# A transformer block on one core: six PSUM banks in one ring, exponentials in pairs, and the work ordered as separate streams

### What does this kernel compute?

```python
def _attn(q, k, v, scale):                       # four of these per image, D = 8
    w = softmax(einsum('bld,bmd->blm', q, k) / scale)
    return einsum('blm,bmd->bld', w, v)
h = concat([inter(ecg) + alpha * intra(ecg), inter(pcg) + gamma * intra(pcg)], -1)
h = concat([cls_tok, h], axis=1)                 # (8, 513, 128)
xn = layernorm(h)
logits = einsum('bhid,bhjd->bhij', heads(xn @ Wq) * SCALE + bias, heads(xn @ Wk))
h = h + einsum('bhij,bhjd->bhid', sigmoid(logits), heads(xn))
xf = layernorm(h)
p = softmax(xf @ Wr + br); vals, idx = top_k(p, 2)
h = h + sum_e cw_e * (relu(xf @ W1[e] + b1[e]) @ W2[e] + b2[e])
```

### Which lines change?

The banks W and T become one ring of six. A step that needs two banks (`exp`, and now `tanh`) takes a pair that starts at an even bank, skipping one if need be, and is signalled and read as a unit; `exp` becomes one instruction over two banks. `qshift` is folded into `shift`. The projections (PROJ) and the heads (HEADS) are two streams, each with a span and lengths of its own, and `weave` takes from the streams whichever next step is due first among those whose needs are already placed. The third expert share ends at tile 36 instead of 33. The setup's scratch bank S moves from T to Y.

```diff
-RING, XRING, TRING = 4, 8, 8
+RING, XRING, TRING, OUTS = 6, 8, 8, 4
-W_SLOTS = {"k": 1, ..., "exp": 2, "xT": 1, ...
+W_SLOTS = {"k": 1, ..., "exp": 2, "tanh": 2, "xT": 1, ...
+PROJ = parse("tk tq qp0 kp0 qp1 kp1 qp2 kp2 qp3 kp3")
 HEADS = parse("""
-    tk tq qp0 kp0 qp1 kp1 tanh0 tanh1 qp2 tanh2 av0 tanh3 kp2 tanh4 av1 tanh5 qp3 tanh6 av2 tanh7 kp3 tanh8 av3 at0 tanh9
-    tanh10 av4 tanh11 tanh12 av5 tanh13 tanh14 av6 tanh15 av7 at1
+    tanh0 tanh1 tanh2 use0 tanh3 tanh4 use1 tanh5 tanh6 use2 tanh7 tanh8 use3 at0 tanh9 tanh10 use4 tanh11 tanh12 use5
+    tanh13 tanh14 use6 tanh15 use7 at1
-SHARE = [0, 6, 12, 18, 24, 33]
+LENGTH = {...}
+LONG = {...}
+SPANS = {'proj': (-0.036, 0.492), 'heads': (0.205, 1.03), 'tokens': (0.03, 0.972), 'route': (1.06, 1.674), 'experts':
+         (0.052, 1.001), 'class': (-0.84, -0.1), 'last route': (0.127, 0.361), 'last gap': (-0.024, 0.517)}
+SHARE = [0, 6, 12, 18, 24, 36]
...
+def needs(k, i, n):
+    if k == "tanh":
+        return [("kp", i // 8 * 2 + i % 2, n)]
+    if k in ("qp", "kp") and n > 0:
+        return [("tanh", i // 2 * 8 + 6 + i % 2, n - 1)]
+    if k == "tk":
+        return [("xp", 0, n)] + [("mix", 0, n - 2)] * (n > 1)
+    if k == "at" and n > 0:
+        return [("mix", 0, n - 1)]
+    if k == "mix":
+        return [("at", 1, n)]
...
 def weave(*streams):
-    return [s for _, _, s in sorted(timed, key=lambda x: x[:2])]
+    while any(queues):
+        free = [q for q in queues if q and all(x in done for x in needs(*q[0][1]))]
+        s = min(free, key=lambda q: q[0][0]).pop(0)[1]
+        out.append(s)
+        done.add(s)
+    return out
...
-        streams.append((HEADS, b, b + 0.0, b + 1.03))
+        streams.append((PROJ, b, *span("proj", b)))
+        streams.append((HEADS, b, *span("heads", b)))
...
 def places():
+    for s in PLAN:
+        n = W_SLOTS.get(s[0], 0)
+        if n:
+            at += at % n
+            k = at % RING
+            count[k] += 1
+            first[s], ready[s], read[s], before[s] = k, len(ready) + 1, count[k], [x for x in last[k:k + n] if x]
+            last[k:k + n] = [(k, count[k])] * n
+            at += n
...
-        T = ctx.enter_context(nc.psum_tensor("T", [P, 2, L], F32))
-        S = T[:, 0, :]
+        S = Y
...
                 elif kind == "exp":
-                    for k in range(2):
-                        wait_full(act, s, k)
-                        a.activation(xe[:, (2 * pair + k) % XRING, :], W[:, slot(s, k), :], ACT.Exp
-                                     ).then_inc(w_read[slot(s, k)], 1)
+                    at = 2 * pair % XRING
+                    wait_full(act, s)
+                    a.activation(xe[:, at:at + 2, :], W[:, slot(s):slot(s) + 2, :], ACT.Exp).then_inc(w_read[slot(s)], 1)
...
                 elif kind == "tanh":
-                    wait(act, logits_in, pair + 1)
+                    wait_full(act, s)
-                    a.activation(te[:, at:at + 2, :], T[:], ACT.Tanh, scale=0.5 * float(DK) ** -0.5).then_inc(te_ready, 1)
+                    a.activation(te[:, at:at + 2, :], W[:, slot(s):slot(s) + 2, :], ACT.Tanh, scale=0.5 * float(DK) ** -0.5
+                                 ).then_inc(w_read[slot(s)], 1)
...
             for s in PLAN:
-                for j in range(W_SLOTS.get(kind, 0)):
-                    wait_read(pe, s, j, before=1)
                 if kind in W_SLOTS:
+                    wait_free(pe, s)
...
                 elif kind == "tanh":
-                    wait(pe, te_ready, pair)
                     for part, (kp, qp) in enumerate(((kh, qh), (kh, ql), (kl, qh))):
                         for r in range(2):
-                            ins = mm(T[:, r, :], kp[head, j, tile(t)], qp[head, j, :], start=part == 0, stop=part == 2)
+                            ins = mm(W[:, slot(s, r), :], kp[head, j, tile(t)], qp[head, j, :], start=part == 0, stop=part == 2)
                 elif kind == "use":
-                    wait(pe, te_ready, 2 * group + 2)
+                    for j in range(2):
+                        wait_read(pe, ("tanh", 2 * i + j, n))
```

More of the change, by code:

```diff
@@ L95, in constants @@
     return c
-RING, XRING, TRING = 4, 8, 8
+RING, XRING, TRING, OUTS = 6, 8, 8, 4
 HALVES, PAIRS = 2, H // 2
-W_SLOTS = {"k": 1, "q": 1, "v": 1, "max": 1, "shift": 1, "norm": 1, "exp": 2, "xT": 1, "tk": 1, "tq": 1, "qp": 1, "kp": 1,
+W_SLOTS = {"k": 1, "q": 1, "v": 1, "max": 1, "shift": 1, "norm": 1, "exp": 2, "tanh": 2, "xT": 1, "tk": 1, "tq": 1, "qp": 1, "kp": 1,
            "mix": 1, "yT": 1, "logits": 1, "rank": 1, "ft": 1, "fu": 1, "fy": 1}
@@ L117 @@
     k q v0 setup0 v1 max0 max1 max2 max3 max4 max5 max6 max7 setup1 max8 max9 max10 max11 max12 max13 max14
-    max15 setup2 neg shift setup3 qshift rcp setup4 setup5
+    max15 setup2 neg shift setup3 rcp setup4 setup5
 """ + EXPS)
 TOKENS = parse("""
-    k q v0 v1 max0 max1 max2 max3 max4 max5 max6 max7 max8 max9 max10 max11 max12 max13 max14 max15 neg shift qshift rcp
+    k q v0 v1 max0 max1 max2 max3 max4 max5 max6 max7 max8 max9 max10 max11 max12 max13 max14 max15 neg shift rcp
 """ + EXPS)
+PROJ = parse("tk tq qp0 kp0 qp1 kp1 qp2 kp2 qp3 kp3")
 HEADS = parse("""
-    tk tq qp0 kp0 qp1 kp1 tanh0 tanh1 qp2 tanh2 av0 tanh3 kp2 tanh4 av1 tanh5 qp3 tanh6 av2 tanh7 kp3 tanh8 av3 at0 tanh9
-    tanh10 av4 tanh11 tanh12 av5 tanh13 tanh14 av6 tanh15 av7 at1
+    tanh0 tanh1 tanh2 use0 tanh3 tanh4 use1 tanh5 tanh6 use2 tanh7 tanh8 use3 at0 tanh9 tanh10 use4 tanh11 tanh12 use5
+    tanh13 tanh14 use6 tanh15 use7 at1
 """)
-HEADS = [("use" if k == "av" else k, i) for k, i in HEADS]
 ROUTE = parse("mix mid lnb yT logits topa topb topc topd rank pos")
@@ L130 @@
 CLASS = parse("cls0 clp0 cls1 cls2 clp2 cls3 clp3 cls4 cls5 clp5 cls6")
[L131 to L136, removed]
-SHARE = [0, 6, 12, 18, 24, 33]
-LONG.update({("tanh", 2 * u + 2): 0.0 for u in range(7)})
-LONG.update({("av", 2 * u): 0.0 for u in range(4)})
-LONG.update({("use", u): 3.3 for u in range(7)})
+LENGTH = {'k': 2.5, 'q': 2.0, 'v': 3.6, 'max': 0.56, 'neg': 2.5, 'shift': 5.5, 'rcp': 1.0, 'exp': 1.8, 'av': 1.2, 'ot': 0.0,
+          'norm': 3.0, 'ln1': 5.0, 'xT': 3.0, 'xp': 3.0, 'tk': 1.01, 'tq': 1.0, 'qp': 0.7, 'kp': 1.0, 'tanh': 2.54, 'use':
+          3.3, 'at': 0.0, 'mix': 1.55, 'mid': 3.0, 'lnb': 4.0, 'yT': 2.55, 'logits': 4.0, 'topa': 2.5, 'topb': 2.5, 'topc':
+          5.0, 'topd': 2.17, 'rank': 2.0, 'pos': 1.5, 'scha': 1.5, 'schb': 1.5, 'schc': 1.5, 'schd': 1.5, 'cls': 3.0, 'clp':
+          1.0, 'setup': 1.0, 'ft': 2.69, 'fu': 2.0, 'fy': 4.2}
+LONG = {('v', 1): 3.0, ('max', 15): 4.0, ('av', 0): 0.04, ('av', 2): 0.0, ('av', 4): 0.0, ('av', 6): 0.0, ('av', 7): 3.0,
+        ('tanh', 2): 0.0, ('tanh', 4): 0.0, ('tanh', 8): 0.0, ('tanh', 10): 0.14, ('tanh', 12): 0.0, ('tanh', 14): 0.0,
+        ('kp', 1): 4.0, ('v', 2): 4.32, ('exp', 5): 2.7}
+SPANS = {'proj': (-0.036, 0.492), 'heads': (0.205, 1.03), 'tokens': (0.03, 0.972), 'route': (1.06, 1.674), 'experts':
+         (0.052, 1.001), 'class': (-0.84, -0.1), 'last route': (0.127, 0.361), 'last gap': (-0.024, 0.517)}
+SHARE = [0, 6, 12, 18, 24, 36]
 def experts(first, end):
@@ L156, in length @@
     return LONG.get(s[:2], LENGTH[s[0]])
+def needs(k, i, n):
[9 more added lines that the diff above has]
+        return [("at", 1, n)]
+    if k == "cls" and i == 0:
+        return [("tq", 0, B - 1)]
+    if k == "cls" and i == 5:
+        return [("pos", 0, B - 2)]
+    if k == "mix" and n == B - 1:
+        return [("cls", 6, B)]
+    if k == "ft":
+        return [("schd", 0, min(b for b in range(B) if i < (NT if b == B - 1 else STAGES[b])))]
+    return []
@@ L159, in weave @@
 def weave(*streams):
-    timed = []
-    for k, (steps, n, start, end) in enumerate(streams):
-        total, at = sum(map(length, steps)), 0.0
+    queues = []
+    for steps, n, start, end in streams:
+        total, at, timed = sum(map(length, steps)), 0.0, []
         for s in steps:
-            timed.append((start + (end - start) * at / total, k, (*s, n)))
+            timed.append((start + (end - start) * at / total, (*s, n)))
             at += length(s)
-    return [s for _, _, s in sorted(timed, key=lambda x: x[:2])]
+        queues.append(timed)
@@ L170, in plan, with span @@
+    out, done = [], set()
+    while any(queues):
[4 more added lines that the diff above has]
+    return out
 def plan():
+    def span(kind, b):
+        start, end = SPANS[kind]
+        return b + start, b + end
     streams = [([(k, i) for k, i in FIRST_HALF], 0, -0.6, 0.0)]
     for b in range(B):
-        streams.append((HEADS, b, b + 0.0, b + 1.03))
+        streams.append((PROJ, b, *span("proj", b)))
+        streams.append((HEADS, b, *span("heads", b)))
@@ L175, in plan @@
         if b + 1 < B:
-            streams.append((TOKENS, b + 1, b + 0.03, b + 1.0))
-            streams.append((ROUTE + SCHED * (b > 0), b, b + 1.06, b + 1.7))
+            streams.append((TOKENS, b + 1, *span("tokens", b)))
```

(71 more changed lines are left out.)

### Where does the old version spend its time?

The page is one execution under the profiler, slowest core; times in us unless marked ns, Lnnn a source line. Parts: engine busy times, 40 slices in busy tenths (PEclk is TensorE's granted clock), DMA queues, the critical chain, the costliest instruction groups (busy, mean ns, idle before and its releaser), DMA issues.

```text
span 821.8 us, 12623 instructions
## 1 busy us (share of the span) xinstructions
PE 679.1 (83%) x3950; PEld 418.6 (51%) x3950; DVE 391.8 (48%) x1251; ACT 453.8 (55%) x971; POOL 204.8 (25%) x234
## 2 busy tenths in 40 slices
PE   6886897989889789988898899888989967849860
PEld 3734342543544365446554655455447636839750
DVE  4416512761575266436633663475436624443325
ACT  2442874686487467746873687467746633325430
POOL 3002000203202220332142214221322334263330
PEclk8577799999989999999999999999999989778995
DMA  8400000000000611221122112211222427744949
GB/s 237 101 0 1 13 1 1 14 1 27 1 14 14 186 41 39 81 84 49 59 68 78 49 50 77 78 36 43 81 82 81 140 88 281 278 144 136 295 156 303
DMA packets 41905, 72.03 MB, mean 88 GB/s; under 512 B 7092, under 2 KB 27102, under 8 KB 41840
## 3 DMA queue, kind: packets, MB, share of 16 engines
q1 hardware_dynamic: 33184, 60.65, 24.2%
q0 software_dynamic: 4416, 8.48, 3.0%
q10 hardware_dynamic: 4240, 2.10, 0.9%
HBM read 60.03 MB, written 16.42 MB: 93 GB/s over the span
## 4 chain that ended last, share of the span: by engine, by line
PE 55%; issue 14%; ACT 13%; DVE 7%; DMA 6%; POOL 4%; SPq 2%; ACTq 0%; POOLq 0%; DVEq 0%
PE T L1162 10%; PE W L1222 7%; PE W L1227 6%; PE AC L1173 6%; PE Y L1184 5%; ACT W L594 5%; ACT te L601 4%; PE W L1133 3%; POOL Xs L522 3%; PE W L1088 3%; DMA fw<-fwd 2%; PE W L1090 2%; PE W L1089 2%; DVE nm L890 1%; PE W L1114 1%
## 5 line engine op out<-in xcount | busy, mean ns | idle before, releaser
L601 ACT ACTIVATE te<-T 128x1024 f32<-128x1024 f32 x128 | 131.7, 1029 | 88.8 <-PE T L1162 87.8
L1162 PE MATMUL T<-qk 64*128 64x512 f32 x768 | 129.8, 444 | 10.8 <-ACT te L601 10.7
L565 POOL DMA_INDIRECT Z<-ys,fr x72 | 74.5, 1035 | 194.1 <-DVE ys L1018 173.4
L655 ACT ACTIVATE hs<-W,fw 128x128 f32<-128x128 f32 x260 | 74.3, 371 | 78.4 <-PE W L1222 76.1
L594 ACT ACTIVATE W<-W,nm 128x512 f32<-128x512 f32 x128 | 85.4, 671 | 22.3 <-DVE nm L890 21.9
L1162 PEld LDWEIGHTS T<-qk 64*128 64x128 f32 x768 | 66.5, 194 | 55.3 <-issue 42.7
L522 POOL DMA_INDIRECT Xs<-rows,posu x64 | 62.7, 979 | 119.2 <-DVE posu L730 101.9
L890 DVE TENSOR_REDUCE nm<-W 128x1 f32<-128x512 f32 x128 | 82.4, 683 | 19.5 <-PE W L1121 19.1
L1222 PE MATMUL W<-fx,fw 128*128 128x128 f32 x520 | 72.4, 283 | 16.5 <-issue 8.0
L1222 PEld LDWEIGHTS W<-fx,fw 128*128 128x128 f32 x520 | 65.5, 195 | 29.6 <-issue 27.9
L588 ACT ACTIVATE xe<-W 128x512 f32<-128x512 f32 x128 | 69.1, 603 | 18.5 <-PE W L1133 17.7
(11 more groups left out here) (238 smaller groups left out, 974.4 us busy)
## 6 DMA issues: line engine op xcount, KB each, us to landing
fw<-fwd SPq DMA_DIRECT2D x65, 578.0 KB, 3.9
fr<-Xs SPq DMA_DIRECT2D x72, 65.0 KB, 2.0
fwd<-in_w SPq DMA_DIRECT2D x2, 2048.0 KB, 14.8
qk<-Z SPq DMA_DIRECT2D x8, 512.0 KB, 7.5
qk<-fwd SPq DMA_DIRECT2D x7, 578.0 KB, 8.7
xin<-in_xT SPq DMA_DIRECT2D x8, 256.0 KB, 2.6
out<-te ACTq DMA_DIRECT2D x8, 256.0 KB, 4.9
Z<-ys,fr POOLq DMA_INDIRECT x72, 3.7
```

Source lines behind the costliest of these rows:

```text
L565: g.indirect_dma_start(Z, bass.IndirectOffsetOnAxis(ap=fr[:, i % RBUF, P:P + 1].bitcast(U32), axis=0), ys[:, i % YBUF, :], None, bounds_ch ...
L601: a.activation(te[:, at:at + 2, :], T[:], ACT.Tanh, scale=0.5 * float(DK) ** -0.5).then_inc(te_ready, 1)
L655: ins = a.activation(hs[:, i % 2, f, :], W[:, slot(s), tile(f)], ACT.Relu, bias=weights_of(i)[:, FW_B1 + f:FW_B1 + f + 1])
L1162: ins = mm(T[:, r, :], kp[head, j, tile(t)], qp[head, j, :], start=part == 0, stop=part == 2)
```

### How fast was the old version?

| | |
|---|---|
| median of three runs | 823.93 us (821.41 to 824.67) |
| the profiled execution's own time | 823.65 us |
| its span in the profile | 821.8 us |
| TensorE matmul busy | 679.1 us, 83% |
| TensorE weight load busy | 418.6 us, 51% |
| ScalarE busy | 453.8 us, 55% |
| VectorE busy | 391.8 us, 48% |
| GpSimd busy | 204.8 us, 25% |
| granted TensorE clock, mean | 0.918 of full |
| DMA, mean | 88 GB/s |

### What happened to the run time?

Run time went down by 4.0%.

The kernel after takes 793.75 us (median; 787.37 us the fastest), against 824.3 us before in the same runs: a ratio of 0.9604, 95% interval 0.956 to 0.9648, so 4.0% faster. A run of 1524 us is left out of the ratio as disturbed.

The account below looks back on a forecast made before the run. TensorE was taken to bound the middle, so shorter waits would give the gain: 30 us from the waits, less 3 us taken back by the last stage, net 27 us, hence 797 us, range 770 to 826.

Parts of the forecast that it names:

- TensorE sets the pace in the middle: Middle, 430 to 520 us: TensorE busy 79.99 of 90 us, ScalarE 55.92, VectorE 44.76; only less matmul work or waiting helps.
- The four named waits of the middle: 250 to 610 us: copy of Y 8.4, exponentials 7.1 and 4.6, tanh 5.7 us; two thirds of 25.8 us should go.
- That shortens the kernel by 4.3 us a stage over seven stages, 30 us: Middle stages: two thirds of the named waits, 4.3 us a stage, gone over some seven stages, a gain of 30 us.
- Six shared banks let the tanh run ahead, and separate streams put other work before the transposes: Middle: TensorE runs a tanh pair ahead of ScalarE, other work precedes the normalising transposes; the means for the 30 us.
- Joining the exponentials frees some 11 us of ScalarE: ScalarE: 128 exponentials of 603 ns become 64 of about 1029 ns, freeing about 11 us, worth little since ScalarE has slack.
- Moving three expert tiles ahead of the tail only shifts matmul work: Tail, 700 to 822 us: no gain from moving tiles; a more tightly packed last stage may take back 3 us.
- The way to the other side: Shared ring: a slowly read maximum's bank holds up tanh pairs, waits grow 3.2 us a stage, about 846 us; slower 0.17.

### Why the prediction came true, and where its sum did not

The forecast was 797 us and the measured time 793.75 us, 4.0% less than before. The total was met by luck in part: three errors made up for each other. Below, the start is the time up to the end of the first image's second attention, the middle is the next six images, and the end is the last image, its routing and the tail of expert tiles. The forecast put a gain of 30 us on the stages of the middle, a loss of 3 us on the end and nothing on the start. In the profiled executions the middle gave 13.0 us, the end gave 7.6, and the start 9.2.

- *TensorE sets the pace in the middle, so that only less matmul work or less waiting can shorten it.* The first part held: TensorE does the same 3950 matmuls, and 25.8 of the 29.9 us that the span lost are its idle time. The second part left out the clock. In the new order with the old banks, and with six banks but one tanh pair at a time, TensorE is idle equally long in the middle, 46.3 and 46.0 us, yet the same matmuls took 429.4 us at a mean granted clock of 0.95 in the one and 419.0 us at 0.97 in the other.
- *The four named waits of the middle (the copy of Y, two for banks held by exponentials, the tanh of T) lose two thirds.* Over the six images of the middle these four were 35.7 us before (10.1, 12.2, 5.1, 8.3), 6.0 us an image. The forecast had 6.5 us, since it took the 360 us from 250 to 610 for four stages, and at 78.6 us an image they hold about four and a half. After, 1.6 and 0.7 us are left, and 10.6 us in which the tanh matmul waits for a bank that a maximum holds: 12.9 us, so two thirds did go.
- *That shortens the kernel by 4.3 us a stage over seven stages, 30 us.* This term failed: the middle gave 13.0 us, 2.2 us an image, and 16.6 us, 2.8 an image, in a kernel that differs from the one after only at its end. New waits took part of the place (6.3 us for the split of the projection input, 4.5 us for a copy on VectorE), so that the idle time fell by 16.0 us only. The matmuls took 3.0 us longer than before at a mean granted clock of 0.96 instead of 0.98; in the kernel with the other end they took 0.9 us less, at 0.97, so this part may be no more than what executions differ by. A named wait that goes isn't time gained until the next one behind it is counted.
- *Six shared banks let the tanh run ahead, and separate streams put other work before the transposes.* Both happen, and neither does it alone, which the sum did not say. With the banks changed alone the kernel was no faster, 1.0026 of before. With the order changed alone (streams, lengths, spans and `weave`) it took 812.73 us, 0.986 of before, and its middle was no shorter (475.7 us against 471.8). The two would multiply to 0.989, and measured together is 0.9604. The main cause of the 4% is this joint effect. The projections' own stream removes the waits for the copy of Y and for a tanh; put back among the heads it returns them, 10.1 and 8.3 us, and the kernel takes 802.09 us. In the new order the six banks are worth 19 us, from 812.73 to 793.75 us, and the running ahead is the smaller part of that: with TensorE made to wait for the last tanh again the kernel takes 798.94 us. The other 13.8 us come with no less idle time in the middle; in the profiled executions the matmuls there take 10.4 us less, at the higher clock. Why the clock holds better with six banks stays open.
- *Joining the exponentials frees some 11 us of ScalarE, which is worth little.* Right in what it is worth: with them one by one again the kernel took 791.02 us, the same within the intervals. The size was too large: the exponentials kept ScalarE busy 64.3 us instead of 69.1, 4.8 us less. The mean of 603 ns times 128 gives 77.2 us, more than the 69.1 us for which they keep the engine busy.
- *Moving three expert tiles ahead of the tail only shifts matmul work; the last stage may take back 3 us.* Wrong in sign for the end as a whole. The tail after the last schedule did grow by 3.4 us, and the last image by 5.2, but the routing between them shrank by 16.3 us, in all 7.6 us gained. Before, expert tiles stood among its steps, and TensorE waited 7.8 us for weights whose load was issued right behind seven other loads and 6.9 us for VectorE's routing of the class tokens; after, these two waits were 1.7 and 1.8 us. With the share of tiles and the two spans of the end put back alone the kernel took 799.93 us.
- *Not foreseen:* the start, 9.2 us shorter, 7.8 of them in TensorE's busy time, at a granted clock of 0.85 for 0.79. The kernels with the lengths, spans and `weave` of the change have 135 to 139 us there on either set of banks, those with the old ones 143 to 145; the same program up to that point took 137.5 us in the kernel that differs only at its end. Why the clock was higher there was not tried.
- *The way to the other side: a maximum's bank, read by two engines, holds up the tanh pairs.* It exists, at 10.6 us in the middle, but was outweighed. Its longest case, in the kernel after, is told below.

### What carries over to other kernels?

When one engine sets the pace, list its waits by what causes each: the order of the work, or the number of buffers. Here more buffers gave nothing in the old order (1.0026 of before), and the new order gave 1.4% with the old buffers and 4.0% with the new; time each alone and both together before one is called useless. Compare the engine's busy time and its clock as well as its waits: two of these kernels with equal idle time in the middle differ by 10 us there. And look for filler work that stands between the steps of a serial chain near the end: with part of it done earlier, and the steps placed closer, the last routing went from 49.9 to 33.6 us, though a load behind the bulk loads landed as late as before.

### What did the runs show of the hardware?

One late reader in the ring can cost more than its wait. In the kernel after, VectorE was still at image 0's second layer norm when a maximum came due; the chain of waits (start us, length us, what) ends in the tanh matmul that needed that bank and waited 3.2 us for it:

```profile
145.29 1.02 DVE rows L732 x4
146.31 0.60 DVE qk L998
146.91 0.61 DVE nm L933
...
147.54 0.79 ACT W L636 x2
...
148.42 1.65 PE W L1203 x6
```

The windows around it, in the columns of the windows above (TensorE's busy time behind the length, the granted clock third from the end): after 4 us in which TensorE was busy for 0.96 us the granted clock is 0.50, and it stays there for the ten microseconds up to 158, though TensorE is busy again for 92% of the last eight.

```profile
144.00:148.00 4.00, 0.96 (x3) 0.21 (x2) 4.00 (x10) 0.91 (x2) 1.88 (x4) 0.97 0.22 66
148.00:150.00 2.00, 1.58 (x7) 0.89 (x7) 1.30 (x3) 2.00 (x7) 0.00 (x0) 0.50 0.00 0
150.00:158.00 8.00, 7.34 (x23) 5.05 (x22) 4.93 (x8) 7.26 (x18) 0.00 (x0) 0.50 0.00 1
158.00:162.00 4.00, 3.99 (x29) 2.35 (x29) 2.86 (x8) 4.00 (x12) 0.00 (x0) 1.00 0.01 4
```

The tanh group of six matmuls takes 1.65 us there, at half clock; at 159.12 us, where the clock is full, such a group takes 0.96 us. The Trainium skill's page "TensorE: Matmul & The Clock Gate" (What's actually happening) has the two states, 1.2 and 2.4 GHz; the levels 0.50 and 1.00 in this trace agree with it.

The same wait of 3.2 us, at the same step, stands in the kernel with one tanh pair at a time, and there the clock was back at 1.00 much sooner:

```profile
152.60:156.00 3.40, 3.40 (x10) 2.16 (x10) 2.48 (x4) 3.40 (x10) 0.00 (x0) 0.50 0.01 2
156.00:160.00 4.00, 2.80 (x13) 1.33 (x12) 2.65 (x5) 4.00 (x11) 0.00 (x0) 1.00 0.00 0
```

With the old end put back, the same wait was followed by 6.8 us at 0.50. So what such a wait costs is not told by its length alone.

A load of 578 KB that landed in 3.9 us at the median took 11.42 us when it was issued right behind seven loads of the same size; in the kernel after, with a median of 4.2 us, it took 11.3 us, and with the old end put back 11.7 us.
